# Layer 1's attention weights folded on VectorE, and the last head of layer 2 summed whole

**Trace summary.** How to read it: one execution, slowest core, us unless ns; L and a number is a source line. 1 busy time by engine, 2 the same in 40 slices (tenths; PEclk the granted TensorE clock), 3 DMA queues, 4 the chain that set the end, 5 groups by cost and what they waited for, 6 DMA issues and landing times. The chain is left out here.

```text
span 1043.3 us, 17819 instructions
## 1 busy us (share of the span) xinstructions
PE 986.9 (95%) x6745; PEld 752.8 (72%) x6745; DVE 842.4 (81%) x1187; ACT 487.5 (47%) x789; POOL 254.4 (24%) x341
## 2 busy tenths in 40 slices
PE   5999999998999999979999998999988999999697
PEld 4766667656566666669999998644437999999563
DVE  4667889505579997789899992699999999999955
ACT  1212222224466566854766874411105666667260
POOL 3010202002234886441121110011002222221214
PEclk9999999999999999999899999999997999999699
DMA  8301211007164200349999992856528999998003
GB/s 253 101 22 40 59 43 41 21 22 268 54 167 119 63 26 32 127 95 229 247 245 216 243 222 43 232 145 141 126 88 209 214 205 198 193 252 179 1 1 98
DMA packets 44271, 137.65 MB, mean 132 GB/s; under 512 B 7185, under 2 KB 12737, under 8 KB 41402
## 3 DMA queue, kind: packets, MB, share of 16 engines
q0 software_dynamic: 15728, 62.56, 29.9%
q1 hardware_dynamic: 25684, 68.73, 21.1%
q10 hardware_dynamic: 2794, 5.50, 1.6%
HBM read 65.77 MB, written 19.81 MB: 82 GB/s over the span
## 5 line engine op out<-in xcount | busy, mean ns | idle before, releaser
L1514 PE MATMUL p_sums<-h,work 125*125 (+1 forms) x1300 | 148.1, 276 | 4.6 <-ACT work L1461 4.6
L1514 PEld LDWEIGHTS p_sums<-h,work 125*125 125x125 f32 x1300 | 146.9, 190 | 4.9 <-issue 4.9
L1514 PE MATMUL p_sums<-h,counts_then_work 125*125 (+1 forms) x1300 | 146.3, 274 | 1.8 <-ACT counts_then_work L1461 1.8
L1514 PEld LDWEIGHTS p_sums<-h,counts_then_work 125*125 125x125 f32 x1300 | 144.8, 188 | 2.2 <-issue 2.2
L1461 ACT ACTIVATE counts_then_work<-counts_then_work,a_src_times_slope 125x1250 f32<-125x1250 f32 x80 | 106.7, 1336 | 72.2 <-DMA counts_then_work<-weights_then_logs 49.4
L982 ACT ACTIVATE relu_scores<-p_scores 125x500 f32<-125x500 f32 x200 | 102.9, 593 | 78.3 <-PE p_scores L1131 78.3
L1461 ACT ACTIVATE work<-work,a_src_times_slope 125x1250 f32<-125x1250 f32 x79 | 102.9, 1334 | 48.2 <-DVE work L1344 27.2
L1339 DVE SCALAR_TENSOR_TENSOR counts_then_work<-weights_then_shift_rows,a_src_times_rest 128x1250 f32<-128x1250 f32 x80 | 118.5, 1511 | 2.8 <-PE p_sums L1514 2.5
L1339 DVE SCALAR_TENSOR_TENSOR work<-weights_then_shift_rows,a_src_times_rest 128x1250 f32<-128x1250 f32 x76 | 112.6, 1515 | 3.8 <-PEq L811 3.1
L1145 PE MATMUL p_heads<-relu_scores,v 125*64 125x250 f32 x800 | 95.3, 380 | 0.0
L1437 POOL DMA_DIRECT2D counts_then_work<-weights_then_logs x48 | 41.8, 872 | 173.1 <-DVE counts_then_work L1339 172.6
(11 more groups left out here) (321 smaller groups left out, 1491.4 us busy)
## 6 DMA issues: line engine op xcount, KB each, us to landing
counts_then_work<-weights_then_logs POOLq DMA_DIRECT2D x48, 625.0 KB, 8.8
weights_then_shift_rows<-shift_rows SPq DMA_DIRECT2D x16, 1250.0 KB, 9.4
work<-weights_then_logs POOLq DMA_DIRECT2D x31, 625.0 KB, 8.5
weights_then_logs<-a_src_rows SPq DMA_DIRECT2D x8, 625.0 KB, 14.5
h_rows<-weights_then_logs SPq DMA_DIRECT2D x10, 451.5 KB
counts_then_work<-a_src_rows SPq DMA_DIRECT2D x7, 625.0 KB, 3.8
h<-h_rows SPq DMA_DIRECT2D x3, 1128.8 KB
weights_x<-in_L_mix_w_qkv ACTq DMA_DIRECT2D x3, 1024.0 KB, 16.9
```

What stands on the lines that cost most here:

```text
L1514: last = pe.matmul(p_o[i][d // PB][0:R, d % PB * OW:(d % PB + 1) * OW], p[j][0:R, d * R:(d + 1) * R], values, start=j == 0 and d % PB == 0 ...
```

**Timings so far.**

| what | value |
|---|---|
| time, median of 3 runs | 1049.1 us (1043.1 to 1050.7) |
| the profiled execution's own time | 1045.04 us |
| its span | 1043.3 us |
| PE busy | 986.9 us, 95% |
| DVE busy | 842.4 us, 81% |
| ACT busy | 487.5 us, 47% |
| PE and DVE busy between 100 and 110 us | 10.00 and 9.14 us |
| PE and DVE busy between 975 and 990 us | 9.09 and 13.30 us, granted PE clock 0.50 |
| PE busy between 990 and 1000 us | 8.98 us, granted PE clock 0.94 |

**Task.**

```python
h = (x @ W).reshape(N, heads, out_ch)              # layer 1: 8 heads of 128, layer 2: 8 heads of 64
a_src = einsum('nhc,hc->nh', h, att_src)           # = x @ (W folded with att_src), one score per node and head
a_dst = einsum('nhc,hc->nh', h, att_dst)
e = leaky_relu(a_src[src] + a_dst[dst], 0.2)
...                                                # softmax of e over the edges of each target
out = segment_sum(h[src] * alpha[:, :, None], dst) + bias
...
x = x + log_softmax(gat2(relu(gat1(xn)))) + mix(xn)
xn = layernorm(x)
logits = xn @ router_w.T                           # 64 experts, top 2, capacity 512
x = x + gate * (gelu(xn @ w1.T + b1) @ w2.T + b2)
```

**Change tried.** In `project` the transposes and the small products on TensorE are gone. The attention vectors are loaded to all partitions, and VectorE multiplies each of the four row blocks of `W1` by them and sums over the 128 channels of each head: one part for each of the two vectors and each row block, four parts after batch 2 of the one-hots and one after each of the batches 3 to 6. The score rows are made in slots 13, 23, 33, 43 and 47: four matmuls write to four groups of 32 output partitions, ScalarE copies the 128 rows out, and one matmul with a matrix of ones adds the four groups. The load of layer 2's weights for their own fold waits for the end of the fold of layer 1.

In layer 2 the last head is summed like the others: all ten tiles of the first 448 columns get their bias, are added and measured, then the last head is normalised. `residual_and_ffn` starts with ten matmuls on zeros, normalises two tiles and then eight, and works in groups of 2, 4 and 4. In layer 1 the load of the fourth head's rows also waits for the second head's exponentials.

```diff
@@ project
+    FIRST_AT = {2: ((0, 0), (0, 1), (0, 2), (0, 3)), 3: ((1, 0),), 4: ((1, 1),), 5: ((1, 2),), 6: ((1, 3),)}
+    ROW_AT = tuple(SEGS * (u + 1) + 3 for u in range(U - 1)) + (SEGS * U - 3,)
...
+            def first_attention(j, k):
+                if k == 0:
+                    dve.wait_ge(att_loaded[j], 16)
+                dve.wait_ge(w1_loaded[0], 16)
+                dve.wait_ge(w1_loaded[1], 16)
+                for n in range(2):
+                    c0, h0 = n * HC2, j * H + n * H // 2
+                    link(dve.tensor_tensor(prod, W1[:, k, c0:c0 + HC2], att1[j][:, c0:c0 + HC2], ALU.mult))
+                    link(dve.tensor_reduce(watt[:, k, h0:h0 + H // 2], prod.rearrange("p (h c) -> p h c", c=C1), AX, ALU.add))
+                if k == KC - 1:
+                    dve.sem_inc(watt_done, 1)
...
             for b in range(cnt.BATCHES):
                 onehots(b)
+                for j, k in FIRST_AT.get(b, ()):
+                    first_attention(j, k)
...
+            def keep_quarters(u):
+                act.wait_ge(row_done, u + 1)
+                if u:
+                    act.wait_ge(sum_done, u)
+                act.activation(quarters, p_qk[1][:, 0:P2], ACT.Copy).then_inc(quarters_out, 1)
...
             def row(u):
-                pe.wait_ge(watt_out, 1)
-                pe.wait_ge(qk_out, 4 * u + 4)
+                pe.wait_ge(watt_done, 2)
+                pe.wait_ge(qk_out, 4 * u + 6 if u < U - 1 else 4 * u + 4)
                 for k in range(KC):
-                    last = pe.matmul(p_qk[1][0:2 * H, 0:P2], watt[:, k, :], xT[u % 2][:, k, :], start=k == 0, stop=k == KC - 1)
+                    last = pe.matmul(p_qk[1][k * SIDE:(k + 1) * SIDE, 0:P2], watt[:, k, :], xT[u % 2][:, k, :], start=True, stop=True)
                 last.then_inc(row_done, 1)
 
-            def w1_turn(h):
...
-                for k in range(KC):
-                    last = pe.transpose(p_cnt[h % 2][:, k * 128:(k + 1) * 128], W1[:, k, h * C1:(h + 1) * C1], ident[:, :])
-                last.then_inc(w1t_done, 1)
-
-            def w1_att(h):
...
-                for k in range(KC):
-                    last = pe.matmul(p_att[:, k, h::H], w1t[h % 2][:, k * 128:(k + 1) * 128], att1[:, h::H], start=True, stop=True)
-                last.then_inc(watt_done, 1)
+            def row_sum(u):
+                pe.wait_ge(sides_ready, 1)
+                pe.wait_ge(quarters_out, u + 1)
+                pe.matmul(p_qk[1][0:2 * H, P2:2 * P2], one_of_each, quarters, start=True, stop=True).then_inc(sum_done, 1)
@@ gat_sums, layer 1
+                    if u == 1:
+                        sp.wait_ge(weights, 2 * T)
                     load(2 * u + 1, 1)
@@ gat_sums, layer 2: rows_without_last_head and the end
+                dve.wait_ge(last_loaded, 32 * T + 48)
+                for d in range(T):
                     dve.wait_ge(sums_out, H * T + d + 1)
-                    return dve.tensor_tensor_reduce(out=f.x1[:, d, part], in0=f.x1[:, d, part], in1=f.gnn_bias[:, part], scale=1.0,
+                    last = dve.tensor_tensor_reduce(out=f.x1[:, d, part], in0=f.x1[:, d, part], in1=f.gnn_bias[:, part], scale=1.0,
                                                     scalar=-3.0e38, op0=ALU.add, op1=ALU.max, accum_out=f.peaks[:, 0, d:d + 1])
...
-                for d in range(PB):
+                for d in range(T):
                     last = dve.tensor_tensor(f.mix[:, d, part], f.mix[:, d, part], f.x1[:, d, part], ALU.add)
                 done(last)
-                for d in range(PB):
+                for d in range(T):
                     last = dve.bn_stats(f.stat[:, d, 0, :], f.mix[:, d, part])
...
-                f.row_statistics(dve, done, 0, PB)
-                for d in range(PB):
-                    f.normalise(dve, d)
...
-                with pe.Fori(0, PAIRS - 1) as u:
+                with pe.Fori(0, PAIRS) as u:
                     for i in range(2):
                         head(u, i, kept)
-                head(PAIRS - 1, 0, kept)
-                last_head(PAIRS - 1)
@@ residual_and_ffn
-    GROUPS = ((0, 3), (3, 7), (7, T))
+    GROUPS = ((0, T - 8), (T - 8, T - 4), (T - 4, T))
+    LOTS = (GROUPS[0], (T - 8, T))
+    WARM_UP = 10
...
+            def keep_warm(times):
+                for _ in range(times):
+                    pe.matmul(p_h[4][0:R, :], zero[:, 0:R], zero[:, :], start=True, stop=True)
...
-            second_lot()
+            for g in range(len(LOTS)):
+                stats(g)
+                for t in range(*LOTS[g]):
+                    normalise(t)
```

More of the change, by code:

```diff
@@ L192, in project @@
     SECOND_AT = (13, 13, 23, 23, 23, cnt.BATCHES, cnt.BATCHES, cnt.BATCHES)
+    FIRST_AT = {2: ((0, 0), (0, 1), (0, 2), (0, 3)), 3: ((1, 0),), 4: ((1, 1),), 5: ((1, 2),), 6: ((1, 3),)}
+    ROW_AT = tuple(SEGS * (u + 1) + 3 for u in range(U - 1)) + (SEGS * U - 3,)
     BUFS = 3
     ROWS = 3
+    assert HC2 == 4 * C1 and KC * SIDE == 128
     RW = [min(128, ET - 128 * r) for r in range(ROWS)]
@@ L219, in project @@
         h1 = [a.rearrange("p (h c) -> p h c", h=H) for a in h1_rows]
-        w1t = [part(arena, 10660 + i * D, 128, D) for i in range(2)]
+        quarters, watt = part(arena, 10660, 128, P2), part(arena, 10660 + P2, 128, KC * SIDE).rearrange("p (k n) -> p k n", k=KC)
+        one_of_each = part(arena, 10660 + P2 + KC * SIDE, 128, 2 * H)
         packed = part(arena, 11684, R, G * P2).bitcast(I32).rearrange("p (g c) -> p g c", g=G)
@@ L302, in _, with load_att1 @@
                                    pattern=[[-1, 128]], channel_multiplier=1).then_inc(ident_ready, 1)
-            with nc.allow_non_contiguous_dma(reason="small attention vectors, once"):
-                for j, a in enumerate((att_src1, att_dst1)):
-                    pool.dma_start(att1[:, j * H:(j + 1) * H], a.rearrange("h c -> c h")).then_inc(att_loaded, 16)
+            def load_att1(j, a):
+                pool.dma_start(att1[j], a.rearrange("h c -> (h c)")[None, :].to_broadcast([128, HC])).then_inc(att_loaded[j], 16)
+            load_att1(0, att_src1)
             for i in range(2):
@@ L313, in _ @@
             pool.sem_inc(iotas, 1)
+            link(pool.memset(watt[:, :, 2 * H:SIDE], 0.0))
+            pool.wait_ge(ident_ready, 2)
+            link(pool.tensor_copy(one_of_each, ident[:, 0:2 * H]))
+            for q in range(1, KC):
+                link(pool.tensor_tensor(one_of_each, one_of_each, ident[:, q * SIDE:q * SIDE + 2 * H], ALU.add))
+            pool.sem_inc(sides_ready, 1)
             def roots(of):
@@ L327, in _ @@
             for q in range(K2 // 2):
+                if q == 0:
+                    roots((2,))
+                    pool.wait_ge(watt_done, 2)
                 if q >= 2:
@@ L536, in _ @@
                     keep_v(2 * u + 1)
[L537 to L546, removed]
+                if slot in ROW_AT:
+                    keep_quarters(ROW_AT.index(slot))
+                if slot - 1 in ROW_AT:
+                    keep_row(ROW_AT.index(slot - 1))
                 if g in (7, 9) and u + 1 < U:
@@ L572, in qk @@
                     pe.wait_ge(qk_out, n - 1)
-                if u and r == 1:
+                if u and r == 3:
                     pe.wait_ge(row_out, u)
@@ L667, in _ @@
                     v(2 * u + 1)
-                    if u < U - 1:
-                        row(u)
-                    else:
+                    if u == U - 1:
                         columns()
-                if u == U - 1 and g == 7:
-                    row(u)
+                if slot in ROW_AT:
+                    row(ROW_AT.index(slot))
+                if slot - 1 in ROW_AT:
+                    row_sum(ROW_AT.index(slot - 1))
                 if slot == 0:
                     turn_edges()
[L676 to L679, removed]
+                if slot == FIRST_COUNT:
                     pe.wait_ge(columns_read, 1)
[L681 to L686, removed]
                 if g in (7, 9) and u + 1 < U:
@@ L1419, in _ @@
                 rows_without_last_head()
[L1420 to L1425, removed]
-                    dve.tensor_scalar(result_of(PAIRS - 1, 1, d), p_o[1][b][0:R, at:at + C], inv[:, d:d + 1], None, ALU.mult).then_inc(sums_out, 1)
+            inverse_totals(H - 1, 1)
+            own = W if BOTH else 0
+            dve.wait_ge(inv_ready, H)
+            for d in range(2 * PB, T):
+                b, at = d // PB, d % PB * OW + own
+                dve.tensor_scalar(result_of(PAIRS - 1, 1, d), p_o[1][b][0:R, at:at + C], inv[:, d:d + 1], None, ALU.mult).then_inc(sums_out, 1)
         @block.gpsimd
@@ L1492, in _ @@
                 pair(u)
[L1493 to L1502 removed]
+            for d in range(2 * PB):
+                result(PAIRS - 1, 1, d)
+            act.wait_ge(sums_out, (H + 2) * T)
         @block.tensor
@@ L1516, in head @@
                     last.then_inc(used, 1)
-            def last_head(u):
-                h = 2 * u + 1
```

(69 more changed lines are left out.)

144 lines of the change are left out of this document (34 added, 110 removed).

**Forecast.** The prediction took TensorE to bound the projection stage. Its terms, -15 us ideal gain, +6 us of waits and +3 us at the end, summed to -6 us: 1043 us, between 1034 and 1051 us.

**Outcome.** Change in run time: +0.65%.

The changed kernel took 1051.62 us (median of 20 executions, 1047.01 to 1061.93), the kernel before 1046.99 us (20 executions, 1041.81 to 1052.06): a ratio of 1.0065, 95% interval 1.0043 to 1.0087. So it is slower, by about two thirds of a per cent; by the two medians alone it is 0.44%, by the two means 0.62%. Six of the 20 executions took 1058.2 to 1061.9 us, at a mean granted clock of 0.959 to 0.962, and the other 14 took 1047.0 to 1053.3 us, on average 1050.2 us or 0.33% above the mean before (1046.8 us). The six are part of all the other figures, and one more execution like them is read further down.

A forecast was written before the change was run, and what follows sets the result against it.

The forecast's parts named there:

- ideal gain: Projection: taking transposes and folding products off TensorE (10.4 us by starts) and quicker score rows (4.5 us) gains about 15 us.
- I take 6 us of the gain back: 9 us remain: Projection: TensorE waits for one-hots of batches 3 to 6, costing 6 us of the 15 us gain.
- Half fits into the 13.41 us wait: Projection: half of VectorE's some 23 us of fold fits its 13.41 us wait for the first counting matmuls.
- just when TensorE arrives 10 us earlier: Projection: the fold's other half stands between one-hots of batches 3 to 6 as TensorE comes 10 us earlier.
- The clock: End, contrary case only: TensorE's clock stays at half over the first feed-forward products, end 7 us longer.
- The score rows: Projection: four matmuls side by side in four column groups plus one adding matmul save 0.9 us each, 4.5 us in all.
- The end: After layer 2: later second normalisation, larger last group and one more transposition make it 3 us longer together.
- The larger last group: Feed-forward: four tiles instead of three, logits grow from 2.83 to 3.7 us, hidden product from 5.13 to 6.9 us.
- The second normalisation: End: 2 us later behind all ten tiles' adds and first statistics on VectorE, mostly hidden behind TensorE's earlier work.
- strongest contrary case: VectorE bounds the whole counting (gain 3 us), half clock lengthens the end 7 us: 1053 us; chance of slower 0.08.

**Why the prediction was wrong.**

The forecast was 1043.0 us, 6 us below the 1049.1 us of three executions, with a range of 1034 to 1051 us. The time came out at 1051.62 us, just above the range; beside the kernel before, with 20 executions each, it is 0.65% slower (interval 0.43 to 0.87%).

**The main cause: the projection gains nothing, because VectorE's new work comes between TensorE and the batches it counts.** The forecast took 15 us as the ideal gain of taking the fold off TensorE, gave 6 us back for waits, and counted on 9 us. The start of this is borne out: at batch 3 of the counting (from zero) TensorE was 12.2 us ahead of the kernel before (58.10 against 70.28 us). That is the 10.4 us of the transposes and products and the 1.8 us of the score rows, which now come later. The step that failed is "I take 6 us of the gain back: 9 us remain". By batch 7 TensorE was 1.1 us behind, so 13.3 us were taken back, and the stage ended 0.4 us later than before. With the four parts of the fold that stand behind batches 3 to 6 left out (11.6 us of VectorE's time), that stage ended 11.1 us sooner and the kernel took 1039.05 us, 12.6 us less than the changed one. The new fold put alone into the old kernel took 1049.51 us, a ratio of 1.0015 (0.9994 to 1.0036): no gain.

The 6 us rest on "Half fits into the 13.41 us wait". That wait was VectorE waiting for TensorE's first counts, and the change moves these 10.7 us forward (from 55.45 to 44.78 us), so less than 3 us of the wait would have been left (13.41 - 10.7, an estimate). The first half of the fold fits only into VectorE's lead: before, batch 3's one-hots were done 11.5 us before TensorE took them, after, they were done 0.06 us before (58.04 and 58.10 us). On its own that half costs little, two waits of 0.54 and 0.69 us with the other half left out. But it leaves no lead, and the forecast, which had seen that the other half stands "just when TensorE arrives 10 us earlier", then took about half of its 11.6 us as the price. The price was the whole of it, and the clock on top. From 66 to 88 us VectorE was busy 21.08 of 22 us; it handed over batches 5.4 to 7.8 us apart, and TensorE before took one every 4.0 us. VectorE's statistics and normalising for later tiles (1.29 and 1.00 us) stand among them too.

Where the 13.3 us went, by the first of two profiles of the changed kernel: waits of 3.57 and 3.19 us for one-hots and for the end of the fold (6.8 us); products at half clock afterwards (6.33 instead of 3.68 us, 5.37 instead of 3.68 us, counts of 1.27 instead of 0.71 us, together 4.9 us); and the score rows that were moved behind (1.1 us). Some 0.5 us is left over. The second wait hangs on the place of the score rows too: batch 6's one-hots were done 2.9 us before these could start, and a later place for them was not tried.

**The clock.** The forecast named it only for the end. In the projection the granted clock fell to a mean of 0.78 from 66 to 88 us, after TensorE had stood idle for 3.57 us. With zero products put into the waits the clock stayed at 1.00, batch 7 came 1.8 us sooner and the stage ended 1.8 us sooner: a small part of the loss. "TensorE: Matmul & The Clock Gate" of the Trainium skill says in its Part 1 that the clock has two levels, 1.2 and 2.4 GHz, that the lower is the default, and that activity releases it; the trace agrees, with a granted clock of 0.50 from 66 to 72 us, right after the idle time, and of 1.00 from 74 to 80 us, after TensorE had been at work again.

**The score rows.** Forecast: 0.9 us saved each by running four matmuls side by side in four column groups. Measured: the four take 0.63 us instead of 1.86 us in a row, the adding matmul 0.59 us, 1.09 us from start to start against 1.80 us, so 0.7 us saved each. The mechanism was right and its size a little too large. "TensorE: Matmul & The Clock Gate" of the Trainium skill, Part 3, reports 2.38 times for three column tiles; the trace agrees in kind, with 1.86 / 0.63 = 3.0 times for four.

**The load in layer 1.** The forecast gave the later load of the fourth head's rows no price, and what it costs is not settled. VectorE waits 3.67 us for it in the first profile. With that wait taken out, the kernel took 1047.68 us, a ratio of 1.0012 (0.9991 to 1.0032) against 1.0065 (1.0043 to 1.0087) with it. Of the 0.53% between, some 0.3% are six of the changed kernel's 20 executions, which took 1058 to 1062 us and of which the kernel without the wait had none in 12; without these six the means are 0.18% apart, some 2 us. The distance from the layer's first exponent to the fourth head's first was 54.31 us without and 56.59 us with the wait, but with the old projection and the wait it was 55.48 us, no more than in the kernel before (55.58 us), where VectorE waits for TensorE instead. So some 2 us is an estimate, and not clear of the scatter.

**The end.** Forecast: 3 us longer. Measured: 0.9 us in the first profile, and 1.3 us with the old projection. The larger last group came as forecast (3.71 us of logits, 6.79 us of the hidden product). The second normalisation came 0.5 us later where 2 us had been forecast, and the first group, now two tiles behind the products on zeros, let the second begin 2.2 us sooner, which the forecast had no term for.

In one more execution of the changed kernel (1059.07 us) this part took 94.1 us, 10.5 us more, with the clock at 0.50 until 995 us and again from 1005 to 1020 us. That is like the 7 us that the forecast kept for its strongest contrary case, 1053 us: VectorE becomes the bound of the whole counting, and TensorE's clock stays at half over the first feed-forward products. The first half of that case is what the projection showed in each profile of the changed kernel; the second half came in one execution and not in the other. That its 1053 us lies near the measured 1051.62 us is chance: it has 3 us of gain left in the projection, where there was none, and 7 us at the end, where the first profile has 0.9 us. The fall of the clock is tied neither to the new end nor to the later load: the kernel with the new fold and the old end showed it too (a hidden product of 9.10 us), and so did the one without the load's wait (9.15 us). Why it comes in one execution and not in the next is open.

So the missing gain explains why the kernel is no faster. Why it is slower is known only in part: about half of the 0.65% are the six executions near 1060 us, and the rest, some 3 us, is about what the 0.4 us of the projection, the 0.9 us of the end and the estimated 2 us of the load add up to.

**What to carry to other kernels.**

Work moved from a bound engine to one that feeds it is free only as far as the feeder's lead reaches at that place. The feeder's waits in the trace of before are not that lead: they end when the bound engine arrives, and the change makes it arrive sooner (here 10.7 us, into a wait of 13.41 us). Read how far apart the feeder can hand over with the new work in it (here 5.4 to 7.8 us) and set that against the taker's step (4.0 us), instead of taking a share of the sum. Here the first half of the fold cost 1.2 us of waits and all of the lead, and the half behind it cost 11.1 us for its 11.6 us. And a wait that holds a load back needs a price like any other line of a diff.

**What the runs showed of the hardware.**

Four matmuls of 32 columns each into four groups of output partitions ran in 0.63 us; the four of 16 columns that were accumulated one after another took 1.86 us.

TensorE's granted clock fell to 0.50 for 15 us late in the kernel while its matmuls were busy 4.46 to 5.00 of each 5 us; in the 5 us before it was 0.95, TensorE was busy 4.26 us, and no idle time was longer than 0.68 us. The same code ran there at 1.00 in another execution. From that fall on about 7 us were lost, of 1050 us. "TensorE: Matmul & The Clock Gate" of the Trainium skill says in Part 1, of the first matmuls of a kernel, that the number of slow ones differs from run to run; these two executions agree in kind, late in the kernel, with 15 us at 0.50 in one and none there in the other.
